# A sparse two-layer graph-attention kernel: gathers, weights, packs and loads issued in another order

**Profile.** The page is one execution under the profiler, slowest core; times in us unless marked ns, Lnnn a source line. Parts: engine busy times, 40 slices in busy tenths (PEclk is TensorE's granted clock), DMA queues, the critical chain, the costliest instruction groups (busy, mean ns, idle before and its releaser), DMA issues.

```text
span 1763.3 us, 22408 instructions
## 1 busy us (share of the span) xinstructions
PE 940.0 (53%) x5942; PEld 652.4 (37%) x5942; DVE 1010.8 (57%) x4629; ACT 577.5 (33%) x839; POOL 733.8 (42%) x1015
## 2 busy tenths in 40 slices
PE   2545465555554656565565665666423245546645
PEld 1322243334332434343343333433323244545544
DVE  2565664695876866767666666766612234444434
ACT  3334455432333343545445455555000000000000
POOL 3434433324223145334244233333356556666554
PEclk8677676766666666867667767777556566555555
DMA  9576587756655576887787887885122223334332
GB/s 366 193 236 200 190 309 243 256 182 228 228 213 200 166 263 239 291 306 268 275 302 272 283 285 281 321 311 196 44 53 51 53 64 76 79 74 86 75 67 59
DMA packets 119471, 347.65 MB, mean 197 GB/s; under 512 B 19472, under 2 KB 93456, under 8 KB 102960
## 3 DMA queue, kind: packets, MB, share of 16 engines
q1 hardware_dynamic: 39712, 277.76, 41.4%
q0 software_dynamic: 19008, 39.57, 11.7%
q10 hardware_dynamic: 60624, 28.86, 6.0%
HBM read 329.21 MB, written 16.91 MB: 196 GB/s over the span
## 4 chain that ended last, share of the span: by engine, by line
issue 24%; DVE 22%; DMA 17%; PE 13%; another core or an unknown queue 11%; POOL 10%; ACT 2%; ACTq 1%; DVEq 0%; SPq 0%; POOLq 0%
POOL work L465 8%; DMA work<-node_table,source 7%; PE acc L631 5%; DMA x_old<-in_x_dram 4%; DMA node_table<-ext 3%; DVE weights L1117 2%; DVE row_list L951 2%; DMA x_in<-node_table 2%; PE packed L521 2%; DVE slots L941 2%; DVE found L951 1%; DVE member L1043 1%; DVE column L955 1%; PE ps_h L563 1%
## 5 line engine op out<-in xcount | busy, mean ns | idle before, releaser
L465 POOL DMA_INDIRECT work<-node_table,source x594 | 579.2, 975 | 280.7 <-issue 170.4
L724 ACT ACTIVATE work<-adj_sb 128x2048 fp8e4<-128x2048 int32 x256 | 486.1, 1901 | 26.2 <-DMA adj_sb<-in_adj_dram 12.8
L631 PE MATMUL acc<-work,weights 128*128 128x129 f32 x1188 | 247.9, 379 | 204.9 <-DVE weights L1117 123.1
L521 PE MATMUL packed<-work,ident_h 128*128 128x512 fp8e4 x1008 | 352.1, 486 | 4.0 <-issue 4.0
L631 PEld LDWEIGHTS acc<-work,weights 128*128 128x128 f32 x1188 | 228.5, 287 | 222.5 <-issue 220.8
L775 ACT ACTIVATE prob<-leaky 128x3 f32<-128x3 f32 (+6 forms) x132 | 25.7, 205 | 819.6 <-DVE leaky L1087 601.6
L441 POOL TENSOR_TENSOR rstd<-var_eps,minus_half 128x1 f32<-128x1 f32 x128 | 78.7, 616 | 512.4 <-DVE var_eps L886 512.4
L1076 DVE TENSOR_TENSOR z<-ps_s,work 128x3 f32<-128x3 f32 (+6 forms) x132 | 20.8, 163 | 423.6 <-remote 248.2
L1117 DVE TENSOR_SCALAR weights<-row_name,row_of,prob 128x128 f32<-128x128 f32 x594 | 166.2, 355 | 21.4 <-PE acc L631 20.3
L521 PEld LDWEIGHTS packed<-work,ident_h 128*128 128x128 f16 x1008 | 124.5, 127 | 131.5 <-issue 83.6
L941 DVE MAX8 slots<-packed 128x8 f32<-128x128 f32 (+2 forms) x608 | 112.7, 260 | 57.5 <-PE packed L521 45.2
(11 more groups left out here) (151 smaller groups left out, 1469.5 us busy)
## 6 DMA issues: line engine op xcount, KB each, us to landing
adj_sb<-in_adj_dram SPq DMA_DIRECT2D x128, 2048.0 KB
work<-node_table,source POOLq DMA_INDIRECT x594
node_table<-ext ACTq DMA_DIRECT2D x128, 65.0 KB
x_in<-node_table ACTq DMA_DIRECT2D x32, 260.0 KB
x_old<-in_x_dram ACTq DMA_DIRECT2D x64, 64.0 KB
x_after_layer<-x_new ACTq DMA_DIRECT2D x64, 64.0 KB
x_old<-x_after_layer SPq DMA_DIRECT2D x64, 64.0 KB
out_dram<-x_new SPq DMA_DIRECT2D x64, 64.0 KB
```

Source lines behind the costliest of these rows:

```text
L465: pool.indirect_dma_start(out=gathered[:, g % LIST_SLOTS, c, :], out_offset=None, in_=table[l], in_offset=bass.IndirectOffsetOnAxis(ap=sou ...
L521: mm = pe.matmul(packed[:, BANK * h:BANK * (h + 1)], ident_h[:, b, :], sign[:, k % 2, first:first + BANK], start=False, stop=(b == PLANES ...
L631: pe.matmul(acc[n % 2][:, 0:DIM + 1], weights[:, w % WEIGHT_SLOTS, :], gathered[:, g % LIST_SLOTS, c, 0:DIM + 1], start=False, stop=(e is ...
L724: nc.scalar.activation(sign[:, k % 2, QCOLS * q:QCOLS * (q + 1)], adj_sb[:, n % ADJ_SLOTS, QCOLS * part:QCOLS * (part + 1)], ACT.Relu, sat ...
```

**Starting point.**

| what | value |
|---|---|
| median of 3 runs | 1771.69 us (1758.03 to 1772.8) |
| the profiled execution's own time | 1764.97 us |
| its span | 1763.3 us |
| TensorE matmul busy | 940.0 us (53%) |
| VectorE busy | 1010.8 us (57%) |
| ScalarE busy | 577.5 us (33%) |
| GpSimd busy | 733.8 us (42%) |
| VectorE busy, 200 to 1180 us | 660.6 us of 980 |
| DMA share, 1000 to 1180 us | 0.83 |
| DMA share, 1240 to 1500 us | 0.27 |
| first gather of layer 1 | 1275.6 us |
| granted TensorE clock, mean | 0.67 |

**Task.**

```python
def layer(h, adj, W, b, a):                      # both layers, up to the layout of W
    Wh = h @ W + b
    e = leaky_relu((Wh @ a[:128])[:, None] + (Wh @ a[128:])[None, :], 0.2)
    return softmax(where(adj > 0, e, -9e15), axis=1) @ Wh

x = x + layer(relu(layernorm(x)), adj, W0, b0, a0)   # b_a is added to e in layer 0
x = x + layer(relu(layernorm(x)), adj, W1, b1, a1)
```

**Change tried.** The sums of layer 0 run at least one round later after their list's extraction. GpSimd issues the gathers of the next round ahead of the node sums and of the power that makes the reciprocal deviation. TensorE packs the second and third quarters together, and the last one ahead of turning the list and projecting. ScalarE casts the third quarter before it copies the turned tile, and loads the old x of the next round's tiles. Layer 1 takes its tiles in the order of the extraction (ten light ones, then one heavy and three light in turn), and VectorE no longer takes the scores of the next unit ahead of the weights of this one.

```diff
-        while waiting and waiting[0].lists[-1].round + 1 < k and lists + len(waiting[0].lists) <= 2:
+        while waiting and waiting[0].lists[-1].round + 2 < k and lists + len(waiting[0].lists) <= 2:
...
-    in_order = [Unit(t, OF_TILE[t]) for t in range(1, TILES)]
+    in_order = [Unit(t, OF_TILE[t]) for t in order if t]
...
+                for e in lists_of(SUMS.get(k + 1, [])):
+                    gather(0, e)
                 for t in tiles_of(SUMS.get(k - 2, [])):
                     node_sums(1, t)
                 for t in tiles_of(SUMS.get(k - 1, [])):
                     power(node_index(1, t))
-                for e in lists_of(SUMS.get(k + 1, [])):
-                    gather(0, e)
...
                 pack_or_turn(k, 1)
+                pack_or_turn(k, 2)
                 if fresh:
                     turn(fresh[0])
-                pack_or_turn(k, 2)
+                pack_or_turn(k, 3)
                 for e in lists[:1]:
                     if e.parts > 1:
                         offsets(e)
                     turn_list(e)
                 if fresh:
                     project(fresh[0])
-                pack_or_turn(k, 3)
                 spread_s(0, SUMS.get(k + 1, []))
...
+                cast_or_keep(2)
                 for t in fresh[:1]:
                     copy_turned(node_index(1, t))
-                cast_or_keep(2)
                 for t in tiles_of(SUMS.get(k - 2, [])):
                     store_table(act, 1, t)
-                for t in tiles_of(SUMS.get(k, [])):
+                for t in tiles_of(SUMS.get(k + 1, [])):
                     load_x_old(act, 0, t)
...
-            scores(UNITS[0])
             for i, u in enumerate(UNITS):
-                mark_lone(1, u)
+                scores(u)
                 if i % 3 == 2 and i // 3 < DENSE_STEPS:
                     dense_scores(1, i // 3)
-                if i + 1 < len(UNITS):
-                    scores(UNITS[i + 1])
-                for e in u.lists:
-                    weigh(1, e)
                 if i:
                     invert(1, UNITS[i - 1])
                     finish(1, UNITS[i - 1])
+                mark_lone(1, u)
+                for e in u.lists:
+                    weigh(1, e)
```

**Predicted.** VectorE was taken to bind the rounds, GpSimd's gathers and stalls layer 1. From 1771.7 us, minus 95 for layer 1, minus 60 for the rounds, plus 10 for one more round, gave 1627 us, 8 in 10 between 1575 and 1685.

**Effect.** Faster: a run takes 7.2% less time than it did.

| | before | after |
|---|---|---|
| median (10 runs each) | 1764.62 us | 1638.3 us |
| ratio after / before | | 0.928, 95% interval 0.9255 to 0.9305 |
| span of the profiled execution | 1763.3 us | 1636.9 us |
| first gather of layer 1 | 1275.6 us | 1174.1 us |
| from there to the end | 487.7 us | 462.8 us |

The kernel became 126 us faster. The split is the surprise: the part up to layer 1 lost 101.5 us, layer 1 only 24.9 us. I had forecast 50 and 95.

The account below looks back on a forecast made before the run.

Parts of the forecast that it names:

- 50 and 95: Rounds up to layer 1: 60 us gained less about 10 for one more round; layer 1: 95 of 120 us.
- these 170 us go, but much returns as other waits; I take 60: Rounds, VectorE: waits of 108.7 us for gathered rows, 41.0 for the pack, 20.0 for old x go; 60 us net.
- about 10 us for one more round at the end: End of the rounds: one more round costs about 10 us, set against the 60 us gained there.
- VectorE waits for the gathers of unit i+1, then the slots fill; GpSimd becomes the limit at 1.24 us a chunk; I take 95 of 120 us: Layer 1: taking weights first and light tiles first removes the causes of stalls, leaving GpSimd's gathers as limit; gains 95 us.
- the 120 us that were called stalls: Layer 1: its 488 us less 368 us for 297 gathers at 1.24 us each.
- The forecast's 3.3 us of TensorE and VectorE for four chunks: Layer 1: a light unit of four chunks needs about 3.3 us there, under the 5 us of its gathers.
- The strongest counter-case: Rounds: gathers waiting for slots hold back the power, 2.5 us in 57 rounds; about 1900 us; slower by over 1%: 0.03.
- The other half of the counter-case: Layer 1 is held by the scores' latency and gains only 20 us.

**Why the prediction was right in its sum and wrong in its parts.**

**The sum.** Forecast 1627 us within 1575 to 1685, measured 1638.3. The forecast took 95 us from layer 1 and a net 50 from the rounds; the traces show 24.9 and 101.5. Two errors of 70 and 52 us cancelled for the most part. The sum was no evidence for the reasons.

**The main cause, which the forecast had but made too small.** In the rounds of layer 0 VectorE stood for gathered rows before it took the scores (108.7 us in 32 waits), because GpSimd issued the gathers only after the variance of the same round: in 31 of 66 lists the scores started within 0.12 us of the last row's landing. Issued ahead of the variance, the rows land a median 11.0 us before their use. That alone, with the sums of layer 0 a round later, gave only 33 us (ratio 0.9804), since VectorE then waited for old x: 94.4 us instead of 20.0. With old x loaded a round ahead as well the kernel took 1681.9 us against 1767.7, and the rounds ended 83.6 of the 101.5 us earlier. These two are the main cause, and most of the gain comes only from both together: each wait stood right behind the other on VectorE. The last 18 us, by one trace of each kernel, came with the packs and the cast moved ahead (the wait for the pack went from 35.0 to 0.5 us).

**The step "these 170 us go, but much returns as other waits; I take 60".** The term was mis-sized: 60 us forecast (50 after the extra round), 101.5 measured. The mechanism was named rightly, waits removed on the engine that binds, but I discounted it too far for waits that return and for the DMA share. The waits did return where only some were removed: the gathers with the later sums alone gave 33 us, the moves on TensorE and ScalarE alone (old x among them) 27, and by the first gather of layer 1 either ended the rounds only 17.7 us earlier, where all moves together took 101.5. From 737 to 1105 us the DMA share rose to 0.96 at a mean 369 GB/s. It did not stop this gain, but in that stretch it leaves little for another.

**The step "about 10 us for one more round at the end".** Not seen. The changed kernel has one round more (68 against 67), but from the start of the last cast of the adjacency to the first gather of layer 1 passed 46.8 us before and 44.9 after. With the sums of layer 0 put back to one round behind their extraction in the changed kernel, all else as changed, the ratio to the kernel before was 0.9296 against 0.928: the extra round neither costs nor gives anything that can be told.

**The step "VectorE waits for the gathers of unit i+1, then the slots fill; GpSimd becomes the limit at 1.24 us a chunk; I take 95 of 120 us".** This failed. I read a wait of 9.73 us whose releaser the profile calls "remote" as a wait for gathered rows. The trace's semaphore events say otherwise. The rows of that wait landed at 1639.02 us, 1.4 us after it began; TensorE's score matmuls are shown to end at 1639.83; their semaphore came at 1647.35, and VectorE started 0.02 us later. In 59 of 66 lists of layer 1 VectorE started within 0.05 us of such a semaphore, while the rows had landed a median 5.95 us earlier. Changing whose gathers come first therefore moved little: with layer 1 changed alone the kernel took 1748.2 us against 1773.7, and layer 1 took 463.6 us, as in the full change.

Of the 120 us that were called stalls, 16 are the time after the last gather, which stayed. The other 104.9 are GpSimd's waits for slots; 95 were to go, 28 went. That GpSimd's issuing is the limit was right for most of layer 1, but before the change as well: about 370 us of 488 and of 463 are the 297 gathers at their 1.24 us. The forecast's 3.3 us of TensorE and VectorE for four chunks is what the sums take with no gathers beside them (245.3 us for 297 chunks with plain loads, 3.3 us per four on the average); beside the gathers they took longer, and the slots still filled.

The start of layer 1 became shorter as forecast, but only in part for the forecast's reason. The first sums came 41.3 us after the first gather before and 7.6 us after. Before, VectorE waited 35.2 us for the first scores. The rows of the first tile landed 16.8 us before that wait ended, and what ended it was a score semaphore that came 31.6 us after the shown end of its matmuls. The start alone is 34 us shorter, more than the 24.9 of the whole stretch, so some of it was given back later.

**What holds layer 1.** Two things: the issuing of the gathers, about 370 of the 462.8 us, and GpSimd's waits for slots, 76.7 us. The slots are freed by sums on TensorE, and its signals, on which VectorE's part of a sum waits, are late. They come late while GpSimd issues gathers. The mean delay behind the shown end of the score matmuls is 0.08 to 0.09 us in the rounds where no gather is begun beside them, and 3.2 to 4.5 us where one is, in the rounds and in layer 1, up to 17 us after the change and once 31.6 before. With the 297 gathers of layer 1 replaced by plain loads of as many bytes on SyncE's queue (wrong rows, and GpSimd idle), all 66 delays were 0.014 to 0.015 us, layer 1 fell from 462.8 to 245.3 us and the kernel to 1419 us, in a single execution. So the gathers on GpSimd, and not TensorE's own work, VectorE's order or the bytes moved, set the length of layer 1. That run takes away the pitch of the gathers and the delays at once. The delays alone can hardly be worth more than the 76.7 us of slot waits and a part of the 16.1 us after the last gather, since the 297 gathers need the rest at their pitch; this estimate rests on GpSimd's account of the stretch, and no run shows it by itself. The granted clock also rose, from 0.58 to 0.71 of full speed in that stretch, but the delays were gone in every list, both in the first 28 us, at a clock of 0.50, and in the next 200, at 0.76. Which part of such a gather holds TensorE's signals up, GpSimd's work on it or the transfers that it starts, wasn't tried and stays open.

The Trainium skill, "Perfetto Trace Analysis", section "Tensor Engine Instruction (MATMUL, LD_WEIGHTS)", says that the end of a matmul in a profile is estimated from its size, not observed. The trace agrees: the shown ends came up to 17 us before the semaphore in the changed kernel. The Trainium skill, "SBUF — State Buffer", section "Who interferes with whom", says of the ports of SBUF that DMA never contends with a compute engine and that TensorE never waits on anyone. No run here shows whether a port is what delays the signals. Read as a rule for when TensorE's results can be used it doesn't hold here: 4.5 us mean delay beside gathers in layer 1, 0.014 us with plain loads.

**The strongest counter-case** ("gathers at the head of the round hold up the power, 2.5 us in each of 57 rounds") did not come. The view of the power's line puts 34.7 us of VectorE's waits down to it before and 36.6 after, 7 waits each, and all of them lie ahead of 208 us, where the node table of layer 0 is built and the change touches nothing. From there on no wait of VectorE is put down to the power in either trace. The other half of the counter-case, that layer 1 is held by the latency of the scores and gains only 20 us, is what happened (24.9 us).

**What to carry to other kernels.**

Several waits in a row on the binding engine have to be removed together: the two parts of the change in the rounds gave 33 and 27 us alone and hid the next wait; by the end of the rounds they were worth 17.7 us each alone, and 101.5 together. A releaser that the profile can't name is no reading; look up which semaphore came last before a sum is built on it, above all for TensorE, whose shown ends are modelled. And where gathers on GpSimd run beside dependent small matmuls, count the time from matmul to signal, not the matmul's own, and beside it the 1.24 us that each gather takes to issue.

**What the runs showed of the hardware that I had not expected.**

- TensorE's completion signals are held up beside GpSimd's gathers: over all lists of layer 1 a mean 3.2 us before and 4.2 us after, up to 31.6 and 17.0 us; 0.014 us when the same bytes come by plain loads from another queue. The busy shares of the page don't show this (TensorE 219 of 463 us busy in layer 1 after).
- A gather's rows land a median 7.1 to 7.4 us after its issue begins beside the adjacency stream, and 3.3 us in layer 1 without it; a plain load of 65 KB on SyncE's queue took 2.0 us.
- Two traces of the same rounds differ by 7 us: 1275.6 and 1282.9 us to the first gather of layer 1, with the rounds unchanged.
